# Logits products over all 128 rows of the operand stacks, with q's shift rows zeroed for each row of the input

### Which function is being tuned?

```python
q, k, v = to_heads(q) * scaling, to_heads(k), to_heads(v)
logits = einsum('abnhd,abmhd->abhnm', q, k) + mask_bias + nonbatched_bias
weights = softmax(logits, axis=-1)
weighted_avg = einsum('abhqk,abhkd->abhqd', weights, v)
out = x + einsum('abne,oe->abno', sigmoid(gate) * weighted_avg, w_o) + b_o
# layer 0 has no mask; layer 1 has one: mask_bias = (mask - 1) * 1e9
```

### Which lines change?

The maxima and exponent products take all 128 partitions of both stacks. Rows 98 and 99 of q's stack, which hold the shifts of the row that used the buffer four rows earlier, are set to zero by a transfer before the maxima: in layer 0 by a new one of two rows, in layer 1 by making the existing one, which writes the mask's factors into rows 96 and 97, four rows long. The semaphore of the stack counts one transfer more in layer 0.

```diff
-MAX_K = (96, 98)
-EXP_K = 100
@@
-        STACK_INC = [6 * 16, 8 * 16]
+        STACK_INC = [7 * 16, 8 * 16]
@@
                     wait(sp, exp_psum, s.plus(-4).count(8, 8), sp_passed)
-                    if l == 1:
-                        sp.dma_start(stack[0][MASK_ROW:MASK_ROW + 2, i], a["q_rows"]).then_inc(stack_in[i], 16)
+                    if l == 0:
+                        sp.dma_start(stack[0][MASK_ROW + 2:MASK_ROW + 4, i], a["q_rows"][2:4]).then_inc(stack_in[i], 16)
+                    else:
+                        sp.dma_start(stack[0][MASK_ROW:MASK_ROW + 4, i], a["q_rows"]).then_inc(stack_in[i], 16)
                         sp.dma_start(stack[1][MASK_ROW:MASK_ROW + 2, i],
@@
                 if of_max:
                     wait(pe, max_done, r.count(8, h - 1))
-                    n, bank_, done = MAX_K[r.layer], max_bank[h % 2], max_psum
+                    bank_, done = max_bank[h % 2], max_psum
                     for t in range(TT):
-                        op = pe.matmul(bank_[:, t, :], q[0:n, t * P:(t + 1) * P], k[0:n, :], start=True, stop=True)
+                        op = pe.matmul(bank_[:, t, :], q[:, t * P:(t + 1) * P], k, start=True, stop=True)
                 else:
                     wait(pe, logits_ready, r.count(8, h - 1))
-                    n, bank_, done = EXP_K, exp_bank[h % 2], exp_psum
+                    bank_, done = exp_bank[h % 2], exp_psum
                     for t in range(TT):
-                        op = pe.matmul(bank_[:, t, :], k[0:n, t * P:(t + 1) * P], q[0:n, :], start=True, stop=True)
+                        op = pe.matmul(bank_[:, t, :], k[:, t * P:(t + 1) * P], q, start=True, stop=True)
@@
-    mask_rows = np.zeros((2, HEADS, TOK), np.float16)
+    mask_rows = np.zeros((4, HEADS, TOK), np.float16)
```

### Where does the old version spend its time?

The page is one execution under the profiler, slowest core; times in us unless marked ns, Lnnn a source line. Parts: engine busy times, 40 slices in busy tenths (PEclk is TensorE's granted clock), DMA queues, the critical chain, the costliest instruction groups (busy, mean ns, idle before and its releaser), DMA issues. The chain is left out here.

```text
span 3499.3 us, 122315 instructions
## 1 busy us (share of the span) xinstructions
PE 3372.0 (96%) x36330; PEld 2680.4 (77%) x36330; DVE 3345.6 (96%) x11714; ACT 2909.7 (83%) x5453; POOL 2984.9 (85%) x2055
## 2 busy tenths in 40 slices
PE   0799999999999999999989999999999999999999
PEld 0587778778877877887767877887787788778776
DVE  7899999999999999999979999999999999999999
ACT  3588898889888988988867888888888888888886
POOL 3489889888988898898948988898889889888986
PEclk9999999999999999999999999999999999999999
DMA  9555555555555555555545555555555555555553
GB/s 391 161 125 118 120 126 119 118 124 127 116 119 126 121 118 123 127 117 118 124 141 116 121 120 127 128 119 121 128 122 120 125 128 119 120 128 124 119 124 102
DMA packets 463478, 454.13 MB, mean 130 GB/s; under 512 B 55456, under 2 KB 453920, under 8 KB 462896
## 3 DMA queue, kind: packets, MB, share of 16 engines
q1 hardware_dynamic: 261584, 258.68, 29.9%
q10 hardware_dynamic: 201824, 194.56, 25.8%
HBM read 182.39 MB, written 67.24 MB: 71 GB/s over the span
## 5 line engine op out<-in xcount | busy, mean ns | idle before, releaser
L998 DVE CUSTOM_DVE_ANT_0 max_bank<-max_bank,bias_q 128x256 f32<-128x256 f32 x4096 | 1621.2, 432 | 96.6 <-PE max_bank L1201 96.0
L556 POOL TENSOR_TENSOR probs_sum<-probs 128x1024 f32<-128x1024 f32 x500 | 1186.5, 2373 | 349.3 <-ACT probs L593 168.6
L1010 DVE TENSOR_TENSOR probs<-exp_bank,bias_k 128x512 f32<-128x512 f32 x2048 | 1378.0, 674 | 3.6 <-PE exp_bank L1206 3.6
L1201 PE MATMUL max_bank<-k_stack,q_stack 96*128 96x256 f16 (+1 forms) x4096 | 784.6, 272 | 6.5 <-DVE row_max L998 3.8
L1206 PE MATMUL exp_bank<-q_stack,k_stack 100*128 100x256 f16 x4096 | 780.9, 272 | 2.4 <-DVE probs L1010 2.2
L591 ACT ACTIVATE probs<-probs,mask_bias 128x1024 f32<-128x1024 f32 (+1 forms) x514 | 560.8, 1138 | 37.8 <-issue 29.7
L593 ACT ACTIVATE probs<-probs 128x1024 f32<-128x1024 f32 (+1 forms) x514 | 512.6, 1044 | 44.5 <-issue 25.3
L998 DVE DVE_READ_ACCUMULATOR2_ANT row_max<- 128x1 f32 x4096 | 532.9, 130 | 0.0
L1214 PE MATMUL av_bank<-probs,v_sb 128*32 128x256 f32 x8128 | 492.1, 382 | 0.2
L1201 PEld LDWEIGHTS max_bank<-k_stack,q_stack 96*128 96x128 f16 (+1 forms) x4096 | 401.6, 98 | 55.7 <-DVE row_max L998 6.8
L1206 PEld LDWEIGHTS exp_bank<-q_stack,k_stack 100*128 100x128 f16 x4096 | 393.7, 97 | 64.8 <-DVE probs L1010 7.9
(11 more groups left out here) (228 smaller groups left out, 6992.9 us busy)
## 6 DMA issues: line engine op xcount, KB each, us to landing
q_stack<-q_hi SPq DMA_DIRECT2D x512, 128.0 KB
k_stack<-k_hi SPq DMA_DIRECT2D x512, 128.0 KB
q_stack<-q_lo SPq DMA_DIRECT2D x256, 128.0 KB
k_stack<-k_lo SPq DMA_DIRECT2D x256, 128.0 KB
x_in<-in_xT ACTq DMA_DIRECT2D x126, 256.0 KB, 3.5
x_in<-layer_out ACTq DMA_DIRECT2D x126, 256.0 KB, 3.6
y<-in_xT ACTq DMA_DIRECT2D x123, 256.0 KB, 3.4
y<-layer_out ACTq DMA_DIRECT2D x123, 256.0 KB, 3.6
```

Of the source, the lines that this page charges most:

```text
L556: pool.tensor_tensor(probs_sum[:, g], pr[:, :, 0, :], pr[:, :, 1, :], ALU.add).then_inc(sum_ready, 1)
L998: op = dve.tensor_tensor_reduce(out=max_bank[h % 2][:, t, :], in0=max_bank[h % 2][:, t, :], in1=bias_q[:, h, t, :], scale=1.0 / FINE, scal ...
L1010: dve.tensor_tensor(probs[:, r.ring(2), h], exp_bank[h % 2][:, :, :], bias_k[:, h], ALU.add).then_inc(logits_ready, 1)
L1201: op = pe.matmul(bank_[:, t, :], q[0:n, t * P:(t + 1) * P], k[0:n, :], start=True, stop=True)
```

### How long did it take before?

| | |
|---|---|
| time, median of 3 | 3501.84 us (3501.17 to 3503.24) |
| profiled execution: its time, its span | 3501.05 us, 3499.3 us |
| TensorE matmuls, weight loads | 3372.0 us (96%), 2680.4 us (77%) |
| VectorE | 3345.6 us (96%) |
| GpSimd, ScalarE | 2984.9 us (85%), 2909.7 us (83%) |
| maxima products (line 1201) | 4096 matmuls, mean 272 ns |
| exponent products (line 1206) | 4096 matmuls, mean 272 ns |
| transfers | 454.13 MB, mean 130 GB/s |

### What was expected?

The prediction took TensorE's step from one matmul to the next to bound the kernel; 0 us for the deeper products and 0 us for the transfers summed to no change, 3501.5 us, between 3493 and 3506 (0.74 for the same).

### What happened to the run time?

Run time stayed within half a per cent, down by 0.32%.

The kernel became 0.3% faster: 3491.22 us, median of 8 runs (3489.41 to 3496.5), against 3503.22 us for the kernel before in runs beside them (3500.49 to 3507.53). The ratio is 0.9968, 95% interval 0.9959 to 0.9977, so 8 to 14 us are gone. The profiled span is 3490.2 us, and 3499.3 us before.

The account below looks back on a forecast made before the run.

Parts of the forecast that it names:

- TensorE sets the pace: Steady loop over rows: TensorE is busy for the whole 1000 us, VectorE for 974 us, so TensorE's matmul-to-matmul step counts.
- The transfers cost nothing: Zeroing transfers, one more per row in the first layer, the existing one doubled in the second: term 0 us.
- The loss that was feared: First layer: the zeroing transfer delays the next row's maxima, at most 38 us, with a quarter of it 3511 us; slower 0.09.
- Depth shows in neither, so the products cost what they cost now: Products of q and k, 110 ns each against 109 ns for projections: 32 products a row at 128 rows, term 0 us.
- The prediction's bound for a gain: Logits products: 0.8 ns back on 8192 of them, 7 us, up to 12 us with rounding, 3490 to 3495 us; faster 0.17.
- odd depth: Logits products: their depth of 96, 98 or 100 rows as possible reason for being 0.8 ns slower than a projection.
- the semaphores that each pair of products waits on and signals: Pairs of logits products: the other explanation offered for the 0.8 ns by which a product is slower than a projection.

### Why was the prediction wrong, and what the time depends on?

The main cause: before the change TensorE, which sets the pace of the loop, lost about 1.7 ns whenever a matmul had another depth (number of contracted rows) than the one before it. The change made all matmuls of the loop 128 deep, and a row of the input went from 13018.3 to 12978.9 ns. With the depth alone changed and the transfers left as they were the kernel took 3490.66 us, against 3491.22 us for the whole change and 3502.9 us before. The table has that and the kernels in which the depths of the two kinds of logits products, maxima and exponents, were set otherwise; the changes of depth are counted in the trace of each kernel:

| depths of maxima, exponents | changes in a row | ns a row | above 12978.9, for each change | us |
|---|---|---|---|---|
| 96 or 98, 100 (before) | 23 | 13018.3 | 1.71 | 3503.22 |
| 96 or 98, 128 | 16 | 13006.6 | 1.73 | 3498.8 |
| 127, 127 | 14 | 13003.3 | 1.74 | 3496.83 |
| 100, 100 | 14 | 13003.3 | 1.74 | 3499.06 |
| 128 and 127 in turn | 32 | 13053 | 2.3 | 3510.09 |
| 128, 128 (the change) | 0 | 12978.9 | | 3491.22 |

The times of the last column come from three series of runs, in which the kernel before took 3502.9 to 3503.47 us. What a change costs depends a little on the counting: the change from the last exponent product to the averages, whose weights have 32 columns, has no late step behind it, and with 128 and 127 in turn the change just ahead of that one has none either. Counted by the late steps that the traces show, 22, 16, 13, 13 and 30 in a row, each costs 1.79, 1.73, 1.88, 1.88 and 2.47 ns.

Point by point:

- "TensorE sets the pace": right. It is busy for 1000 of 1000 us in both kernels, and the 39.4 ns a row that its steps lost were 39.4 ns of the period; 256 rows make 10.1 us of the 12 us that the median fell by. VectorE, at 974 us of 1000, had the room to follow (977 us after).
- "The transfers cost nothing": right. With the new transfers alone the kernel took 3502.01 us, ratio 1.0001 (0.9992 to 1.001). The loss that was feared, maxima that wait for the zeroing transfer and 3511 us, did not come, although the second layer's transfer grew from 0.30 to 0.34 us.
- "Depth shows in neither, so the products cost what they cost now": this is the step that failed. The term was put at 0 us and measured 10.1 us of gain (39.4 ns in each of 256 rows). The prediction read 110 ns for eight logits products and 109 ns for twelve projections as equal, and the difference was most of the gain. In unrounded start times the steps were 113.1 and 108.3 ns in turn for the maxima, 111.8 and 108.3 ns for the exponents, 110.4 ns on average against 109.2 ns after: 1.2 ns for each of 32 products, some 39 ns a row. The mean of a block hides that pattern, and a timeline in steps of 10 ns shows 0.88 us for eight products before (882 ns) and after (873 ns).
- The prediction's bound for a gain, in case the odd depth of a logits product explained the 0.8 ns by which it was slower than a projection, was 7 us and with rounding up to 12 us, 3490 to 3495 us. It held the outcome, in part by luck: start times rounded to 10 ns allow up to 2.9 ns a product, 24 us, so those rows did not bound the gain at 12 us. A faster kernel was given a chance of 0.17 because the semaphores that each pair of products waits on and signals seemed to explain the 0.8 ns as well. They do not: with the depth alone changed every product has the same waits and signals, and its steps are 109.2 ns. Depth had been set aside without asking the start times which step was late.
- The bound spoke of "odd depth" as such. That is not the mechanism either: with all logits products 127 rows deep the two exponent products of a pair follow each other after 108.4 ns, 127 and 100 rows give the same period, and taking turns between 128 and 127 costs the most of all.

The scatter of durations was in the profile's reach before the change: 270 to 275 ns for one and the same form of matmul, in a stretch in which TensorE is busy throughout, against 272 to 273 ns after. Together with three depths in one row it was a sign that the neighbours of a matmul might matter.

The Trainium skill, "TensorE: Matmul & The Clock Gate", section "LDWEIGHTS (loading the stationary operand)", states that a weight load goes by its columns and not by the contracted rows. The traces agree, with a mean of 97 to 98 ns for the logits products' weights of 96, 98, 100 and 128 rows. The Trainium skill, on the same page, section "Back-to-back issue gap", gives N / 2.4 + 2.5 ns as the gap of an isolated matmul of N columns at the full clock, which for 256 columns makes an estimate of 109.2 ns; for a stream of weight loads and matmuls it calls the formula too low at 128 columns and too high at 512. This loop is such a stream, and its regular step after the change, 109.17 ns at a granted clock of 1.00, agrees with the formula; the 110.4 ns that logits products took on average before (441.5 ns for 113.1 + 108.3 + 111.8 + 108.3) stood 1.2 ns above it.

Not settled: the depth of the weights and that of the streamed operand always changed together, so the runs do not tell which of them counts. What inside TensorE is late is not shown either; the traces only narrow it down. The weight load of a late matmul starts under 2 ns behind the matmul before it, as the others do, and lasts 98 to 99 ns, against 98 ns after the change; the late matmul starts 12 to 13 ns behind the end of that load where a regular one starts 10 ns behind it. A change costs 2.3 ns when the next matmul changes again, and 1.7 ns where steps of 108 ns follow; that these steps are time given back is an interpretation.

### What carries over to other kernels?

Where TensorE is busy throughout, with matmuls as short as these (256 columns, 109 ns), keep one depth for neighbouring matmuls: fill the shorter operands up with rows of zeros (here they already lay in the stacks) rather than slicing them to the rows that carry data, and count the changes of depth, not the rows. Here 23 changes in a row of 141 matmuls were worth 0.3% of the time. A difference of 1 ns in a step that occurs thousands of times is not rounding until the unrounded start times say so; a period taken from the first and the last start of an operation that occurs once in a turn resolves it, and a wide spread of durations for one form of matmul is the first hint.

### What did the hardware show that had not been expected?

- A matmul of 256 columns starts 109.17 ns after the one before as long as the depth stays at 128. After a matmul of another depth than its predecessor the next one starts 112 to 113 ns later on average (111 to 115 ns singly), whether the depth fell or rose, and by one row (128 to 127) as by 32 (128 to 96). This is between matmuls of 128 weight columns; no late step was seen where the next matmul was one of the averages, with 32.
- The steps behind such a late start are 108.3 ns where no further change falls due, and the net cost of a change came out at 1.7 ns; with a change at every matmul it is 2.3 ns.
- How deep the products are made no difference: with 100 and with 127 rows in all of them a row of the input took 13003.3 ns both times.
